# A graph network's first layer: loads for two groups at a time, pair numbers held on the chip, count stores issued by ScalarE

## The diff under test

Loads come for two groups at once: one transfer of indices, one that packs edge features with embeddings, one of offsets. The pair numbers stay in the chip's memory as bfloat16 from the setup on and are no longer written and loaded. The stores of counts go from SyncE to ScalarE, two groups per store, behind the store of the embedding parts, which becomes one. GpSimd gets one more wait ahead of a group's gathers: the count products of the group two before. The one-hot tiles, messages and window tiles have four buffers in place of two; the window sum of a group comes one step later on TensorE and VectorE. Counts are moved out of PSUM bank by bank (five copies in place of three).

```diff
+        def duo(g):
+            return g.base // 2 % 2
+
+        def duo_arrived(eng, sems, g, adds):
+            eng.wait_ge(sems[duo(g)], g.turn(UNROLL) * adds + adds)
+
+        def duo_taken(eng, sems, g, adds):
+            wait_count(eng, sems[duo(g)], g.turn(UNROLL) * adds)
+
+        def edge(g):
+            return pack[duo(g)][:, g.base % 2, 0:T * D].rearrange("p (t d) -> p t d", d=D)
+
+        def emb(g):
+            return pack[duo(g)][0:EMB_ROWS, g.base % 2, T * D:PACK]
+
+        def parts(g, part):
+            return emb_parts[duo(g)][:, g.base % 2, part, :]
+
+        def store_counts(act, g, groups):
+            for half in range(2):
+                act.dma_start(a["counts"][half].rearrange("(b r) (h l) -> (r h) b l", r=2, l=SRC_LO)[:, bass.ds(g.times(PAIRS_G), groups * PAIRS_G), :],
+                             counts[duo(g)][half * SRC_HI:(half + 1) * SRC_HI, 0:groups * PAIRS_G, :]).then_inc(stored[duo(g)], 16)
+
...
         @block.sync
         def _(sp):
             def step(at):
-                if g := at(0):
-                    s, k = g.slot(UNROLL), g.times(1)
+                g = at(0)
+                if g and g.base % 2 == 0:
+                    d, k = duo(g), Group(g.base // 2, g.i)
+                    chunk = k.base if g.i is None else g.i * (UNROLL // 2) + k.base
                     fetched(sp, gathered, g, GATHERED, UNROLL)
+                    if g.base + 1 < G or g.i is not None:
+                        fetched(sp, gathered, next_of(g), GATHERED, UNROLL)
                     sp.nop(nofuse=True)
-                    sp.dma_start(idx[s][:], pick(a["src"], k)).then_inc(idx_in[s], 16)
-                    free(sp, msg_ready, g, UNROLL)
-                    free(sp, w.hot_ready, g, UNROLL)
-                    sp.dma_start(edge[s][:].rearrange("p t d -> p (t d)"), pick(a["e32"], k)).then_inc(loaded[s], 16)
-                    sp.dma_start(negrel[s][:], pick(a["negrel"], k)).then_inc(loaded[s], 16)
-                    sp.dma_start(pair[s][:], a["pair_cols"][:, bass.ds(g.times(PAIRS_G), PAIRS_G), :]).then_inc(loaded[s], 16)
-                    free(sp, emb_left, g, UNROLL)
-                    sp.dma_start(emb[s][:], pick(a["emb_pack"], k)).then_inc(emb_in[s], 16)
-                if g := at(3):
-                    s = g.slot(UNROLL)
-                    sp.wait_ge(count_moved, g.times(len(PIECES), len(PIECES)))
-                    for half in range(2):
-                        sp.dma_start(a["counts"][half].rearrange("(b r) (h l) -> (r h) b l", r=2, l=SRC_LO)[:, bass.ds(g.times(PAIRS_G), PAIRS_G), :],
-                                     counts[s][half * SRC_HI:(half + 1) * SRC_HI]).then_inc(stored[s], 16)
+                    sp.dma_start(idx[d][:].rearrange("p g t -> p (g t)"), pick(a["src_duo"], chunk)).then_inc(idx_in[d], 16)
+                    free(sp, msg_ready, g, UNROLL - 1)
+                    free(sp, w.hot_ready, g, UNROLL - 1)
+                    sp.dma_start(pack[d][:].rearrange("p g c -> p (g c)"), pick(a["pack_duo"], chunk)).then_inc(loaded[d], 16)
+                    sp.dma_start(negrel[d][:], a["negrel"][bass.ds(g.times(1), 2), :, :].rearrange("g p t -> p g t")).then_inc(loaded[d], 16)
 
...
         @block.gpsimd
         def _(pool):
@@ -1249,9 +1262,11 @@
                     s = g.slot(UNROLL)
                     free(pool, msg_ready, g, UNROLL)
                     pool.nop(nofuse=True)
-                    arrived(pool, idx_in, g, 16)
+                    duo_arrived(pool, idx_in, g, 16)
                     pool.nop(nofuse=True)
-                    gather_rows(pool, a["table"][0], idx[s], rows[s], gathered[s])
+                    wait_count(pool, count_mm, g.times(BANKS, -BANKS))
+                    pool.nop(nofuse=True)
+                    gather_rows(pool, a["table"][0], idx[duo(g)][:, g.base % 2, :], rows[s], gathered[s])
...
             def step(at):
                 if g := at(1):
-                    s, s2 = g.slot(UNROLL), g.slot(2)
-
-                    arrived(dve, loaded, g, LOADS)
-                    wait_count(dve, count_mm, g.times(len(PIECES), -len(PIECES)))
-                    arrived(dve, emb_in, g, 16)
-                    wait_count(dve, emb_out[s], g.turn(UNROLL) * 32)
-                    vec.tensor_copy(emb_parts[s][:, 0, :], emb[s][:]).then_inc(emb_high, 1)
-                    vec.tensor_tensor(hot_row[s2][:], spread(p_iota[:, 0:P], [P, PAIRS_G, P], 1),
-                                      spread(pair[s][:, :, 0], [P, PAIRS_G, P], 2), ALU.is_equal)
+                    s = g.slot(UNROLL)
+                    pair = a["pair_cols"][:, bass.ds(g.times(PAIRS_G), PAIRS_G), :]
+
+                    wait_count(dve, count_mm, g.times(BANKS, BANKS * (1 - UNROLL)))
+                    vec.tensor_tensor(hot_row[s][:], spread(p_iota[:, 0:P], [P, PAIRS_G, P], 1),
+                                      spread(pair[:, :, 0], [P, PAIRS_G, P], 2), ALU.is_equal)
+                    vec.tensor_tensor(hot_lo[s][:], spread(p_iota[:], [P, PAIRS_G, SRC_LO], 1),
+                                      spread(pair[:, :, 1], [P, PAIRS_G, SRC_LO], 2), ALU.is_equal).then_inc(pair_hot_ready, 1)
+                    duo_arrived(dve, loaded, g, LOADS)
+                    duo_taken(dve, emb_out, g, 16)
+                    vec.tensor_copy(parts(g, 0), emb(g)).then_inc(emb_high, 1)
+                    free(dve, w.acc_ready, g, UNROLL)
+                    arrived(dve, gathered, g, GATHERED)
+                    vec.tensor_add(rows[s][:], rows[s][:], edge(g)).then_inc(added, 1)
                     done(dve, emb_high, g)
                     free(dve, emb_low, g, 1)
-                    vec.tensor_sub(emb_rest[:], emb[s][:], emb_parts[s][:, 0, :]).then_inc(emb_left, 1)
-                    vec.tensor_tensor(hot_lo[s2][:], spread(p_iota[:, P:], [P, PAIRS_G, SRC_LO], 1),
-                                      spread(pair[s][:, :, 1], [P, PAIRS_G, SRC_LO], 2), ALU.is_equal).then_inc(pair_hot_ready, 1)
+                    vec.tensor_sub(emb_rest[:], emb(g), parts(g, 0)).then_inc(emb_left, 1)
+                    done(dve, added, g)
+                    vec.tensor_scalar_max(msg[s][:], rows[s][:], 0.0).then_inc(msg_ready, 1)
                     done(dve, emb_left, g)
-                    vec.tensor_copy(emb_parts[s][:, 1, :], emb_rest[:]).then_inc(emb_mid, 1)
-                    arrived(dve, gathered, g, GATHERED)
-                    vec.tensor_add(rows[s][:], rows[s][:], edge[s][:]).then_inc(added, 1)
+                    vec.tensor_copy(parts(g, 1), emb_rest[:]).then_inc(emb_mid, 1)
+                if g := at(3):
+                    w.add_window(dve, g)
+                if g := at(1):
                     done(dve, emb_mid, g)
-                    vec.tensor_sub(emb_parts[s][:, 2, :], emb_rest[:], emb_parts[s][:, 1, :]).then_inc(emb_low, 1)
-                    done(dve, added, g)
-                    vec.tensor_scalar_max(msg[s2][:], rows[s][:], 0.0).then_inc(msg_ready, 1)
-                if g := at(2):
-                    w.add_window(dve, g)
+                    vec.tensor_sub(parts(g, 2), emb_rest[:], parts(g, 1)).then_inc(emb_low, 1)
...
         def _(act):
             def step(at):
                 if g := at(1):
-                    s = g.slot(UNROLL)
-                    arrived(act, loaded, g, LOADS)
-                    w.one_hot(act, g, negrel[s])
-                    wait_count(act, stored[s], g.turn(UNROLL) * 32)
-                    for i, (b0, b1) in enumerate(PIECES):
-                        act.wait_ge(count_mm, g.times(len(PIECES), i + 1))
-                        nc.scalar.copy(counts[s][:, 2 * b0:2 * b1, :].rearrange("q (b i) l -> q b (i l)", i=2),
-                                       p_count[:, b0:b1, 0:2 * SRC_LO]).then_inc(count_moved, 1)
-
-                if g := at(2):
-                    s, k = g.slot(UNROLL), g.times(1)
+                    duo_arrived(act, loaded, g, LOADS)
+                    w.one_hot(act, g, negrel[duo(g)][:, g.base % 2, :])
+                    if g.base % 2 == 0:
+                        duo_taken(act, stored, g, STORES)
+                    for i in range(BANKS):
+                        act.wait_ge(count_mm, g.times(BANKS, i + 1))
+                        at_pair = g.base % 2 * PAIRS_G + 2 * i
+                        nc.scalar.copy(counts[duo(g)][:, at_pair:at_pair + 2, :].rearrange("q i l -> q (i l)"),
+                                       p_count[:, i, 0:2 * SRC_LO]).then_inc(count_moved, 1)
+                g = at(2)
+                if g and (g.base % 2 == 1 or (g.i is None and g.base == G - 1)):
                     done(act, emb_low, g)
-                    first = 0
-                    for layer, rows in EMB.items():
-                        act.dma_start(pick(a["emb_parts"][layer].rearrange("g s e n -> g s (e n)"), k).rearrange("s (r c) -> r s c", c=P),
-                                      emb_parts[s][first:first + rows * T, :, :]).then_inc(emb_out[s], 16)
```

(109 more changed lines are left out.)

## The computation

```python
h = jnp.maximum(_layernorm(x, axis=-1), 0.0)
# first layer: the one that changes
m = jax.nn.relu(h[src] + edge_attr_32)
x = x + (1.0 + eps[0]) * h + jax.ops.segment_sum(m, dst, num_segments=12500)
...
# third layer: sums over the same edges the other way, by counts kept from the first layer's pass
deg = jax.ops.segment_sum(jnp.ones(400000), src, num_segments=12500)
norm = jax.lax.rsqrt(1.0 + deg)[:, None]
xs = norm * h
x = x + norm * (jax.ops.segment_sum(xs[dst], src, num_segments=12500) + xs)
```

## The kernel as it stood

| | |
|---|---|
| Time before, median of 3 (lowest to highest) | 15,108.36 us (15,104.39 to 15,111.35) |
| Profiled execution: time, span | 15,108.74 us, 15,106.7 us |
| Busy over the span: PE, DVE, ACT, POOL | 79%, 83%, 49%, 63% |
| Mean granted TensorE clock over the span; from 500 to 4,300 us | 0.886; 0.66 |
| First layer's pass, from 500 to 4,300 us: PE, DVE, ACT, POOL busy | 2,212.68, 2,961.62, 2,111.58, 2,880.91 us |
| DMA there | 70% of the engines' time, 126 GB/s |

### Profiler output for the unedited kernel

How to read it: one execution, slowest core, us unless ns; L and a number is a source line. 1 busy time by engine, 2 the same in 40 slices (tenths; PEclk the granted TensorE clock), 3 DMA queues, 4 the chain that set the end, 5 groups by cost and what they waited for, 6 DMA issues and landing times. The chain is left out here.

```text
span 15106.7 us, 428042 instructions
## 1 busy us (share of the span) xinstructions
PE 11876.8 (79%) x109342; PEld 9066.7 (60%) x109342; DVE 12509.6 (83%) x29790; ACT 7435.9 (49%) x23180; POOL 9522.4 (63%) x10157
## 2 busy tenths in 40 slices
PE   1555555555549999999999999967788888888888
PEld 1444444444446666666666666744566666666666
DVE  5777777777759999999999999910499999999998
ACT  0555555555536666666666666500144444444443
POOL 3777777777756666666666666500277777777775
PEclk8666666666669999999999999989899999999999
DMA  3666766666642222222222222179411111111111
GB/s 93 121 126 126 127 126 126 126 126 127 126 82 37 36 36 36 36 36 36 36 36 36 36 36 36 28 287 407 168 24 24 24 24 24 24 24 24 24 24 23
DMA packets 2705870, 1153.64 MB, mean 76 GB/s; under 512 B 2232498, under 2 KB 2650073, under 8 KB 2704124
## 3 DMA queue, kind: packets, MB, share of 16 engines
q1 hardware_dynamic: 2212179, 930.36, 26.2%
q0 software_dynamic: 312320, 178.52, 9.2%
q10 hardware_dynamic: 181250, 43.25, 1.4%
HBM read 767.02 MB, written 383.38 MB: 76 GB/s over the span
## 5 line engine op out<-in xcount | busy, mean ns | idle before, releaser
L1350 POOL DMA_INDIRECT w_rows<-table,w_idx x9375 | 8929.0, 952 | 4067.9 <-issue 2174.3
L1588 PE MATMUL w_p_w<-w_w,w_ht 128*128 128x256 f32 x12500 | 3006.2, 388 | 118.4 <-DVE w_prodv L1532 117.8
L1333 PE MATMUL w_p_deg<-w_hot_lo,w_hot_row 128*128 128x196 bf16 x6250 | 1838.6, 341 | 1590.1 <-DVE w_hot_lo L1278 1517.3
L1588 PEld LDWEIGHTS w_p_w<-w_w,w_ht 128*128 128x128 f32 x12500 | 2272.9, 190 | 666.1 <-issue 292.7
L1146 ACT ACTIVATE w_dist<-row_iota,w_negrel 128x32 f32<-128x32 f32 x9375 | 2182.4, 315 | 315.0 <-issue 290.8
L1798 DVE TENSOR_TENSOR w_prod<-w_p_xe,w_he 128x512 f32<-128x512 f32 x3125 | 2135.4, 683 | 4.3 <-PE w_p_xe L1941 4.3
L1559 ACT ACTIVATE w_ht<-w_p_h 128x512 f32<-128x512 f32 x1875 | 851.3, 527 | 2464.7 <-PE w_p_h L1579 2464.7
L1307 ACT CAST w_counts<-w_p_count 128x784 bf16<-128x784 f32 x1875 | 1250.9, 706 | 1439.0 <-PE w_p_count L1334 1429.8
L1333 PEld LDWEIGHTS w_p_deg<-w_hot_lo,w_hot_row 128*128 128x128 bf16 x6250 | 843.1, 135 | 1722.0 <-issue 1624.0
L1334 PE MATMUL w_p_count<-w_hot_lo,w_hot_row 128*128 128x196 bf16 x6250 | 1853.9, 342 | 0.0
L1964 PE MATMUL w_p_sgt<-w_prod,w_wc 128*32 128x128 f32 x25000 | 1331.7, 284 | 85.4 <-ACT w_sgt L1877 63.9
(11 more groups left out here) (208 smaller groups left out, 18956.5 us busy)
## 6 DMA issues: line engine op xcount, KB each, us to landing
counts<-w_counts SPq DMA_DIRECT2D x1250, 245.0 KB
d_rows<-counts SPq DMA_DIRECT2D x388, 784.0 KB
w_rows<-table,w_idx POOLq DMA_INDIRECT x9375
w_rel_row<-rel_row SPq DMA_DIRECT2D x625, 120.0 KB
w_edge<-e SPq DMA_DIRECT2D x625, 80.0 KB
w_idx<-src SPq DMA_DIRECT2D x1875, 2.5 KB
w_negrel<-negrel SPq DMA_DIRECT2D x1875, 2.5 KB
w_nodes<-split SPq DMA_DIRECT2D x1875, 2.0 KB
```

What stands on the lines that cost most here:

```text
L1333: nc.tensor.matmul(p_deg[:], hot_row[s2][:, b, :], hot_lo[s2][:, b, :], start=False, stop=False, skip_group_check=True)
L1350: pool.indirect_dma_start(out=rows[:, t, :], out_offset=None, in_=table[0:N, :], in_offset=bass.IndirectOffsetOnAxis(ap=idx[:, t:t + 1], a ...
L1588: last = nc.tensor.matmul(p_w[(g.base * len(BANKS) + bank) % WBANKS][:, (t - t0) * 256:(t - t0 + 1) * 256], ht[g.slot(UNROLL)][:, k, t * P ...
```

## Timing with the edit

Run time went up by 2.4%.

The changed kernel takes 15,476.89 us (15,461.84 to 15,482.13) where the kernel before takes 15,104.53 us beside it: a ratio of 1.0245, 95% interval 1.0234 to 1.0256, some 372 us longer. All of it is in the first layer's pass, which lasts until about 4,700 us instead of 4,340; the later layers keep their lengths.

A forecast was written before the change was run, and what follows sets the result against it. GpSimd's gathers bound the first layer's pass, about 3,941 us, and stay unchanged; 0 to 15 us gained plus a few at the ends, the new wait mostly met: no measurable change, 15,105 us, range 15,055 to 15,195.

The forecast's parts named there:

- What bounds the pass: First layer's pass: GpSimd's five gathers a group set the pace, 6.3 us a group, about 3,941 us for 3,125 gathers.
- The floor of 35 us: GpSimd in the first layer: some 35 us less if every gather kept 1.25 us spacing; 0 to 15 us expected.
- The way from landing to the products: First layer, gathers' landing to count products' end: 4.9 us VectorE work, 0.8 us stall, 3.7 us products, 9.4 us in all.
- So 3.2 us remain for landing and for jitter, and the wait should mostly be met.: GpSimd's new wait, first layer: two groups of gathers take 12.6 us, the way to the products 9.4 us.
- The rival named: First layer: pair stores delay gathers and ScalarE; wait late 0.2 us per group, 125 us, about 15,230 us; slower 0.31.
- ScalarE held up by its stores: First layer: part of the slower case, pair stores hold ScalarE up; no size of its own, slower 0.31.

## Afterwards

### Why the prediction failed

**The cause of the slowdown.** GpSimd's gathers pace the first layer's pass, back to back, and the change made them wait for TensorE's count products of two groups earlier, while stores of counts for two groups at once made the gathers land later. Landing plus the way from there to the products, 5.0 + 9.8 us, no longer fit in the 12.9 us that two groups of gathers take, and GpSimd, which has no time to spare, lost the difference: 1.6 us in the mean in about every third group (149 of 436 between 1,000 and 4,000 us). With that one wait taken away and all else as changed, the kernel took 15,106.3 us, a ratio of 1.0003 to the kernel before (0.9993 to 1.0013), where the full change took 15,476.9 us (1.0245). With the wait moved one group further back it took 15,108.6 us (1.0002).

**What bounds the pass: right.** The prediction held that GpSimd's five gathers a group at 1.25 us each set the pace and that removing loads, or moving stores to ScalarE, gains nothing. The run without the wait is the proof: fewer loads, no loads of pair numbers, stores on ScalarE, and 2,381 gathers in 3,000 us where the kernel before issues 2,379, each as long as before (0.956 us). The floor of 35 us that might have been won was not touched.

**The way from landing to the products: right in size, in part by luck.** It was put at 9.4 us: 5.7 us for VectorE, from its busy time and its stall before the window sum, and 3.7 us for the products. One loop of the timeline after shows 9.8 us (14.75 less 5.0): 5.4 us until VectorE has built the one-hot tiles, 3.6 us until the products end, and 0.7 us more until the gather starts, which the sum did not have.

**The step that failed: "So 3.2 us remain for landing and for jitter, and the wait should mostly be met."** No number stood against those 3.2 us; the landing of the gathers, from the end of a group's fifth gather to the addition that waited for it, was the missing term of the sum. It was in the trace of the kernel before: 2.6 us in the median of the groups that waited, 3.6 us at the ninth tenth. With 9.8 us for the way and 12.9 us for two groups of gathers, the loop had 12.9 - 9.8 - 2.6 = 0.5 us of room and not three. At that size the missing term cost little: with the wait alone in the kernel before, the time rose by 51 us (1.0033), with landings of 2.80 us, and stayed inside the forecast range. What broke the forecast is that the changed kernel moved the term, to 4.99 us: 9.8 + 5.0 = 14.8 us against 12.9.

**The rival named was the right one, and its price was too low.** The prediction named late landings behind pair stores as the strongest way to be slower, at 0.2 us a group and 125 us, a time of 15,230 us that lay above the range it gave, and it gave slower a chance of 0.31. The idle time ahead of a group's first gather grew by 0.55 us in the mean, which is 344 us for 625 groups. With counts stored one group at a time the landing was 3.30 us and the loss 99 us (1.0066); with the pair store issued a group earlier 3.65 us and 192 us (1.0121). Of the 372 us some 51 are the wait's own, 273 went with the pair stores, and the other 48 were not traced to a part of the change.

**ScalarE held up by its stores: seen, but not the cause.** It waits up to 4.8 us for stores to leave the two buffers, 312 us between 1,000 and 4,000 us. Without GpSimd's new wait it still waits 207 us and nothing is lost; with the store issued earlier its wait is gone and 192 us are still lost; and from the one-hot tile to the end of the products it takes 3.2 us in the mean, with that wait and without.

**What stays open.** Whether the size of the burst or its place among the gathers makes the landing long was not separated: moving the pair store, at the same size, shortened the landing by 1.3 us, and storing half as much at a time by 1.7 us. The loads for two groups (288 KB) move at the same time as the late gathers, so they may have a part when they meet a pair store; with joined loads and single stores the landing was 3.30 us, against 2.80 us in the kernel before with the wait alone. A run meant to price pair stores alone, in the kernel before with SyncE issuing them, took 16,017.5 us (1.0604), since the index loads behind the stores came late as well.

### What to carry to other kernels

Before a wait is added to the engine that sets the pace, write down the loop it closes with every term, the landing of the transfers included, and compare it with the work that the engine has queued in between: here 9.8 + 5.0 us against 12.9 us. A wait one group older cost nothing here, since the loop then fits in three groups of gathers (15,108.6 us, 1.0002). Joining stores saved issues on engines that had time here, and was paid in the landing of the gathers, 4.99 us with pair stores and 3.30 us with single ones; so look at who waits for small transfers that move beside large stores.

### What the runs showed that was not expected

Gathers of GpSimd landed 11.1 to 12.1 us after the issue of a pair of 490 KB stores behind a 135 KB one, which ScalarE issues, where their fifth ended 5.8 to 7.9 us after that issue. The packet records show that their data moved late and not only their signal: the last data packet ended 3.6 us after the fifth gather in the median, and 1.5 us after it in the kernel before. Without GpSimd's wait the landings were longer still, 5.71 us, and cost nothing, since four buffers of rows covered them. And an index load that SyncE issued right behind a pair of such stores on its own queue took 2.3 to 2.8 us to issue in all 305 cases of that run, where 0.35 us is usual with no pair store just ahead; behind the stores of one group, in the kernel before, it took 0.89 us in the median.
